# Moving the one-time weight products of a cross-attention from the projection stage into the first round of the self-attention, in a two-layer decoder kernel

**Profile.** How to read it: one execution, slowest core, us unless ns; L and a number is a source line. 1 busy time by engine, 2 the same in 40 slices (tenths; PEclk the granted TensorE clock), 3 DMA queues, 4 the chain that set the end, 5 groups by cost and what they waited for, 6 DMA issues and landing times. The chain is left out here.

```text
span 1169.5 us, 15801 instructions
## 1 busy us (share of the span) xinstructions
PE 923.4 (79%) x4764; PEld 688.6 (59%) x4764; DVE 616.2 (53%) x1494; ACT 360.0 (31%) x815; POOL 295.4 (25%) x379
## 2 busy tenths in 40 slices
PE   7658999879978999999989975667764748888740
PEld 6435555567856777878866753455543646666530
DVE  5746899624437755565413546686755312222255
ACT  3405666623324332222311212333331103333200
POOL 8301223201111311222110222031311551111176
PEclk9878999989989999999999996989886879999975
DMA  6742331060000000000009000000003122222133
GB/s 231 222 139 95 101 90 36 1 275 1 1 1 1 1 1 0 1 0 0 1 30 389 23 0 1 1 1 0 1 1 145 68 99 82 91 90 92 58 97 118
DMA packets 40705, 75.55 MB, mean 65 GB/s; under 512 B 5056, under 2 KB 32064, under 8 KB 39744
## 3 DMA queue, kind: packets, MB, share of 16 engines
q1 hardware_dynamic: 34240, 59.90, 15.2%
q0 software_dynamic: 6400, 14.82, 3.8%
HBM read 49.40 MB, written 25.17 MB: 64 GB/s over the span
## 5 line engine op out<-in xcount | busy, mean ns | idle before, releaser
L1142 PE MATMUL ff_u<-XT,pack 128*128 128x256 f32 (+1 forms) x640 | 147.0, 383 | 16.1 <-DVE ff_hidden L1328 15.3
L1142 PEld LDWEIGHTS ff_u<-XT,pack 128*128 128x128 f32 x640 | 118.7, 190 | 40.7 <-DVE ff_hidden L1328 24.6
L705 DVE TENSOR_REDUCE at_neg_max<-at_row 128x2 f32<-128x512 f32 x128 | 84.6, 676 | 35.2 <-PE at_row L533 34.9
L238 POOL TENSOR_SCALAR n_spread<-n_moments 128x2 f32<-128x2 f32 x40 | 9.0, 225 | 339.1 <-DVE n_moments L212 339.0
L1201 ACT ACTIVATE ff_act<-ff_u 128x256 f32<-128x256 f32 (+1 forms) x80 | 33.9, 427 | 167.9 <-PE ff_u L1142 167.8
L651 ACT ACTIVATE at_probs<-at_col 128x512 f32<-128x512 f32 x128 | 69.5, 595 | 52.0 <-PE at_col L548 51.8
L1165 PE MATMUL ff_y<-pack,ff_hidden 128*128 128x256 f32 x368 | 81.1, 380 | 1.9 <-DVE ff_hidden L1335 1.9
L2282 PE MATMUL ex_u<-pack,ex_x_t 128*128 x192 | 67.2, 473 | 16.2 <-issue 15.0
L1165 PEld LDWEIGHTS ff_y<-pack,ff_hidden 128*128 128x128 f32 x368 | 69.2, 190 | 11.7 <-DVE ff_hidden L1335 2.7
L1328 DVE TENSOR_TENSOR ff_hidden<-ff_act,ff_u 128x256 f32<-128x256 f32 x64 | 26.7, 417 | 76.0 <-ACT ff_act L1201 75.9
L2241 POOL DMA_DIRECT2D expert_out<-ex_y_sb x48 | 26.0, 542 | 125.7 <-ACT ex_y_sb L2326 125.7
(11 more groups left out here) (298 smaller groups left out, 1981.6 us busy)
## 6 DMA issues: line engine op xcount, KB each, us to landing
pack<-in_pack SPq DMA_DIRECT2D x1, 6424.0 KB, 19.7
sorted_rows<-zeros SPq DMA_DIRECT2D x1, 6144.0 KB, 35.5
ex_rows<-sorted_rows SPq DMA_DIRECT2D x48, 128.0 KB, 2.0
expert_out<-ex_y_sb POOLq DMA_DIRECT2D x48, 128.0 KB, 2.0
pack<-in_pack SPq DMA_DIRECT2D x1, 4352.0 KB, 13.5
m_down<-in_pack SPq DMA_DIRECT2D x1, 4096.0 KB, 12.9
parts_q<-ph_parts_q SPq DMA_DIRECT2D x8, 384.0 KB, 2.8
parts_k<-ph_parts_k SPq DMA_DIRECT2D x8, 384.0 KB, 3.6
```

What stands on the lines that cost most here:

```text
L705: eng.tensor_reduce(neg_max[:, t, G * g + 2 * pair:G * g + 2 * pair + 2], bank_row[:, 2 * pair:2 * pair + 2, :], AX.X, ALU.max, negate=Tru ...
L1142: last = eng.matmul(bank_u[u % 2][:, w, :], weights[:, i, col:col + P], c.XT[:, bass.ds(i * B * S + S * b.n, S)], start=i == 0, stop=i == ...
```

**Timings so far.**

| what | before |
|---|---|
| time, median of 3 runs | 1169.97 us (1168.68 to 1172.55) |
| the profiled execution | 1171.5 us, its span 1169.5 us |
| TensorE matmul busy | 923.4 us, 79% |
| VectorE busy | 616.2 us, 53% |
| ScalarE busy | 360.0 us, 31% |
| GpSimd busy | 295.4 us, 25% |
| mean DMA rate over the span | 65 GB/s |

**Task.**

```python
# first sublayer: 16 heads of 16 features
q, k, v = (split_heads(x @ w + b) for w, b in ((wq, bq), (wk, bk), (wv, bv)))
probs = softmax(einsum('bhqd,bhkd->bhqk', q, k) * scale)
ctx = einsum('bhqk,bhkd->bhqd', probs, v)
return ctx @ wo + bo
...
# second sublayer: keys and values from the cache (the context) and from x
q = x @ wq.T; k = concat(k_cache, x @ wk.T); v = concat(v_cache, x @ wv.T)
attn = softmax(einsum('bqd,bkd->bqk', q, k) * scale)
return einsum('bqk,bkd->bqd', attn, v) @ wo.T
```

**Modification.** The products are taken out of project_heads and cut into six pieces of four matmuls (fuse), one behind the row scores of each of the first six units of attention's first round. They go in turn to the two banks bank_y and bank_o, which nothing else uses in that round up to the bias row. Each piece from the third on waits until ScalarE has emptied the bank's last piece (keep_fuse), and the bias row waits for all six. The two products of 512 columns become four matmuls of 256 columns each; the number of multiplied columns is the same. The pack loads stay where they are.

```diff
@@ project_heads
-        bank_f = [c.psum(f"ph_f{n}") for n in range(4)]
-        pe_fuse, act_fuse = c.sem("ph_pe_fuse"), c.sem("ph_act_fuse")
...
                 laps(eng, [(project, (0,))], 2)
 
-                eng.wait_ge(c.in_fuse, 16 * 2)
-                for n, (left, right) in enumerate(((c.x0_q, c.x0_k), (c.x0_v, c.x0_o))):
-                    for j in range(DC):
-                        for i in range(DC):
-                            last = eng.matmul(bank_f[n][:, j * D:(j + 1) * D], left[:, i, j * P:(j + 1) * P], right[:, i, :],
-                                              start=i == 0, stop=i == DC - 1)
-                    last.then_inc(pe_fuse, 1)
-                for j in range(DC):
-                    for i in range(DC):
-                        last = eng.matmul(bank_f[2 + j][:, :], c.x0_q[:, i, j * P:(j + 1) * P], c.ctx_all[:, i, :],
-                                          start=i == 0, stop=i == DC - 1)
-                    last.then_inc(pe_fuse, 1)
-                for n in range(2):
-                    eng.wait_ge(act_fuse, n + 1)
-                    for m in range(2):
-                        at = (2 * n + m) * P
-                        for i in range(DC):
-                            last = eng.matmul(bank_f[n][:, m * D:(m + 1) * D], c.ctx_all[:, i, at:at + P], c.x0_o[:, i, :],
-                                              start=i == 0, stop=i == DC - 1)
-                    last.then_inc(pe_fuse, 1)
...
                 laps(eng, [(add_bias, (0,))], 2)
-
-                for n, dst in enumerate((c.x0_qk, c.x0_vo)):
-                    eng.wait_ge(pe_fuse, n + 1)
-                    eng.activation(dst[:, :, :], bank_f[n][:, :].rearrange("p (j d) -> p j d", j=DC), ACT.Copy).then_inc(act_fuse, 1)
-                for j in range(DC):
-                    eng.wait_ge(pe_fuse, 3 + j)
-                    eng.activation(c.x0_g[:, j, :], bank_f[2 + j][:, :], ACT.Copy).then_inc(act_fuse, 1)
-                for n in range(2):
-                    eng.wait_ge(pe_fuse, 5 + n)
-                    eng.activation(c.ctx_vo[:, 2 * n * D:2 * (n + 1) * D], bank_f[n][:, :], ACT.Copy).then_inc(act_fuse, 1)
@@ attention, TensorE
+                def fuse(b, n):
+
+                    if b.past(1) or n >= FUSES:
+                        return
+                    bank = (bank_y, bank_o)[n % 2]
+                    if n == 0:
+                        eng.wait_ge(c.in_fuse, 16 * 2)
+                    if n >= 2:
+                        eng.wait_ge(act_fuse, n - 1)
+                    for m in range(2):
+                        for i in range(DC):
+                            if n < 2:
+                                left, right = ((c.x0_q, c.x0_k), (c.x0_v, c.x0_o))[n]
+                                last = eng.matmul(bank[:, m, :], left[:, i, m * P:(m + 1) * P], right[:, i, :],
+                                                  start=i == 0, stop=i == DC - 1)
+                            elif n < 4:
+                                j = n - 2
+                                last = eng.matmul(bank[:, m, :], c.x0_q[:, i, j * P:(j + 1) * P], c.ctx_all[:, i, m * S:(m + 1) * S],
+                                                  start=i == 0, stop=i == DC - 1)
+                            else:
+                                at = (2 * (n - 4) + m) * P
+                                last = eng.matmul(bank[:, m, :], c.ctx_all[:, i, at:at + P], c.x0_o[:, i, :],
+                                                  start=i == 0, stop=i == DC - 1)
+                    last.then_inc(pe_fuse, 1)
+
                 def bias(b):
                     if not b.past(1):
+                        eng.wait_ge(act_fuse, FUSES)
...
                         if a and u == 5:
                             turn_max(a, 0)
+                        if a:
+                            fuse(a, u)
@@ attention, ScalarE
+                def keep_fuse(b, n):
+
+                    if b.past(1) or n >= FUSES:
+                        return
+                    bank = (bank_y, bank_o)[n % 2]
+                    dst = (c.x0_qk, c.x0_vo, c.x0_g[:, 0:1, :].rearrange("p j (m t) -> p (j m) t", m=2),
+                           c.x0_g[:, 1:2, :].rearrange("p j (m t) -> p (j m) t", m=2),
+                           c.ctx_vo[:, 0:2 * D].rearrange("p (m d) -> p m d", m=2),
+                           c.ctx_vo[:, 2 * D:4 * D].rearrange("p (m d) -> p m d", m=2))[n]
+                    eng.wait_ge(pe_fuse, n + 1)
+                    eng.activation(dst, bank[:, :, :], ACT.Copy).then_inc(act_fuse, 1)
...
                     for u in range(UNITS):
+                        if a:
+                            keep_fuse(a, u)
                         if b:
                             exp(b, u)
```

More of the change, by code:

```diff
@@ L512, in attention @@
         pe_y = c.sem("at_pe_y")
+        pe_fuse, act_fuse = c.sem("at_pe_fuse"), c.sem("at_act_fuse")
+        FUSES = 6
         pe_dve_bias, BIAS_TURNED, BIAS_READY = c.sem("at_pe_dve_bias"), 1, 2
```

**After the run.** The edit hardly moved the run time (+0.24%).

| what | before | after |
|---|---|---|
| time, median of 20 runs each | 1169.97 us (1167.30 to 1172.55) | 1172.82 us (1171.11 to 1175.76) |
| ratio to before, 95% interval | | 1.0024 (1.0015 to 1.0033) |
| span of the profiled execution | 1169.5 us | 1169.7 us |
| TensorE matmul busy, whole span | 923.4 us | 919.2 us |
| TensorE matmul busy, 57 to 65 us | 6.39 us | 0.17 us |

The kernel is slower by 2.85 us at the median, 0.24%: within 0.3%, but clear of the noise. The ratios given in this document are estimated apart from the medians and are not their quotients; the two differ by up to 0.1%. The two profiled executions lie close together (1171.5 and 1171.71 us) because that of before is high and that of after low among the runs of their kernels; so the cause is read from the stage of the change and not from the ends of the two spans.

The account below looks back on a forecast made before the run. The prediction took both changed stretches to be bound by transfers, not TensorE; its terms, -0.6 + 1 + 1 - 2.2, gave about -0.8 us, hence 1169.3 us, in a range of 1165.5 to 1173.0 us.

Parts of the forecast that it names:

- sum of -0.8 us: Whole kernel: -0.6 (projection end) + 1 (second half late) + 1 (fifth piece) - 2.2 (full clock) = about -0.8 us.
- Taking the products away: Projection stage: its end, set by last store and last product eviction, comes forward by only about 0.6 us.
- Four pieces of products: Attention's first round: 7.2 us of products use about 1.5 us of waits and the 7 us wait, nearly free.
- the cold TensorE: Start of attention: 1.2 GHz for some 4 us, about 2 us more cost, second half about 1 us late.
- The fifth piece: Attention's first round: delays the turned maxima by another 1 us.
- the sixth to hide in the wait for them: Attention's first round: the sixth piece hides in the wait for the turned maxima, which ended at 88.02 before.
- A TensorE kept at full clock: Stretch from 88.00 to 93.70 us, at clock 0.50 before: becomes 2 to 2.5 us shorter.
- The strongest way to a slower kernel: First round all at 1.2 GHz: six pieces cost 21 us, 9 hidden, time about 1178 us.

**Why the prediction failed: the product work was free, the order behind it was not.**

The prediction was 1169.3 us, slightly faster than the 1169.97 us before, from a sum of -0.8 us. The kernel took 1172.82 us, 2.85 us more than before. That is still inside the stated range (1165.5 to 1173.0 us) and within 0.3% as forecast, but only just inside, and by another mechanism than the one described, so it speaks for the width of the range and not for the reasoning. The main cause is one place in ScalarE's program. Attention takes the maxima of its row scores, TensorE turns (transposes) them, ScalarE copies them out of PSUM, and a DMA puts them back as operands of the column scores. In unit 5 of attention's first round the change puts the copy of the sixth product ahead of the copy of the first turned maxima. The maxima are turned by TensorE before the sixth product is made, but ScalarE waits 1.97 us for that product first, so they are copied at 83.52 us instead of 80.92, and the column scores start at 90.88 us instead of 88.02. From the start of the transposes to the column scores it was 7.52 us before and 10.10 us in the change.

- With the copies of the products put behind the others in each unit and TensorE's program untouched, the transposes-to-column-scores distance was 7.64 us again, the column scores started at 87.66 us, and the time was 1170.75 us against 1170.57 us of the kernel before on that chip. Beside the unedited change on a second chip the swap took 1173.01 us to 1170.35 us, and the distance from 10.14 to 7.33 us.
- With the old placement of the products and five idle ScalarE copies of 2.71 us in all ahead of the same copy, the column scores started at 91.06 us and the time was 1174.04 us against 1170.57 us. So the delay alone is enough to make the loss.

The Trainium skill says on its page "PSUM — Partial Sum Buffer", section "Engine vs sequencer instructions", that the queues of ScalarE, VectorE and GpSimd are "strict FIFO"; the 2.74 us between the start of the transposes and the copy of their result, with another copy's wait in between, agree.

Point by point:

- Taking the products away was to bring the projection stage's end forward by about 0.6 us: about right. From the stage's last store to the first DMA of attention it was 4.54 us before and 4.06 in the change, 0.48 us less (0.16 us against another profile with the products in the old place, which had 4.22). The first row scores started only 0.2 us earlier, at 64.83 us against 65.03, since the last store itself was issued 0.27 us later. In the time this term is not to be seen: with no products in either place it was 0.9996 of before (0.9982 to 1.0009).
- Four pieces of products were to be nearly free, and the cold TensorE to make the second half of the row scores about 1 us late: the mechanism was right and the size too large. TensorE was without a gap and at clock 0.52 from 65.00 to 70.95, longer than the 4 us expected; the first product took 3.62 us for its 8 records, twice what they take at the full clock (1.89), and yet the second half began only 0.18 us later, since there was more waiting to fill than reckoned, the 6.99 us wait for operands above all. In a second profile of the change it began at 76.95 us, earlier than before.
- The fifth piece was to delay the turned maxima by another 1 us, and the sixth to hide in the wait for them: this is the step that failed. The transposes started 0.28 us later, of which the fifth piece made 0.10, so it cost next to nothing. The sixth stands behind the transposes on TensorE and would hide there, but its copy stands ahead of theirs on ScalarE. The sum was made on TensorE's program alone; the order of ScalarE's was in the diff and was not laid beside it. The term that the sum had at nothing is 2.32 us, between the transposes and their copy, and with the 0.28 us ahead of it and the DMA behind it the column scores came 2.86 us late.
- A TensorE kept at full clock was to make the stretch from 88.00 to 93.70 us 2 to 2.5 us shorter: it didn't come about. The clock was 0.99 from 77.9 to 88.0 us, as forecast (0.67 before), but the late maxima left TensorE idle for 3.75 us, and it started the column scores at 1.2 GHz again (0.50 over the stretch). With the copies swapped that wait was 1.29 us, its first column scores took 0.61 us instead of 1.03, and the stretch had clock 0.70: a part of the gain. The first residual addition then stood at 126.36 us against 127.25 before, so about 0.9 us in the trace, in which an earlier start of the stage of about 0.7 us is contained; no gain in time is shown by both chips.
- The strongest way to a slower kernel, a TensorE held at 1.2 GHz through the first round, was the wrong one. The clock rose during the products (0.52 until 70.95, and four row scores in 0.60 us from 72.89 on). In the kernel without products it stayed at 0.50 throughout and no loss showed, though there no product filled the gaps; the case that was feared, all six products at half clock, did not occur in any run. Its price doesn't come out of its own terms either: 21 us less 9 hidden would be about 1182 us, not 1178.

What stays open: the size of the loss. It was 1.0024 (1.0015 to 1.0033) in the first measurement and 1.0006 (0.9991 to 1.0022) on the second chip, and in the profiles the delay of 2.9 us at the column scores was 3.1 us at the first residual addition but 0.9 us where the second sublayer starts (its first matmul at 242.7 us against 241.8). With a second profile of the change against one of the swapped order the difference was 2.1, 2.5 and 2.0 us at these three places, and the kernel with the delay alone was 3.0, 3.8 and 3.8 us later than the kernel before. So few profiles can't say whether later rounds took up a part or chance did. Whether the change loses against the kernel before on every chip is thus open; that it loses against its own swapped order, 2.8 us (0.9 to 4.7) on one chip, is not.

**What to carry to other kernels.**

Work that is moved into an idle gap of one engine brings a consumer with it on another. Lay the moved copy into that second engine's program too, and ask of each instruction behind it whether something critical now waits for a wait that isn't its own; a copy of one-time work belongs behind the copy that the next transfer hangs on. And before any such move, ask what ends the stage that is relieved: here a store landed only shortly before the last copy ended, and taking all 13.6 us of product matmuls out of it brought its end forward by 0.2 to 0.5 us.

**What the runs showed of the hardware.**

- TensorE at half clock showed no cost where transfers set the pace. In the kernel without products it had 15.1 us of matmul work in the 23.2 us from 64.8 to 88.0, all at 0.50 (the kernel before 10.94 us, at 0.83 and 0.67), and the times can't be told apart (0.9996, 0.9982 to 1.0009); that kernel had no products to make either, so a small cost may hide behind a small gain. Before a low granted clock is called a cause here, see whether TensorE also ends the waits of that stretch.
- A stage that the change doesn't touch varies by almost as much (2.5 us) as the change moved the time (2.85 us). From the first to the last weight load of the rounded attention's scores four profiles show 141.7 to 141.9 us (before, the change twice, the swapped order) and three others 144.3 (delay alone, no products, the swapped order again). They differ in TensorE's clock at its entrance, 0.68 to 0.72 in the four and 0.54 to 0.56 in the three: over 700 to 730 us

```profile
700.00:730.00 30.00, 15.21 (x43) 0.68 0.00 0
```

  with the swapped order in its first profile, and in its second

```profile
700.00:730.00 30.00, 15.88 (x37) 0.55 0.00 0
```

  The first four matmuls of the scores took 1.98 us in the one and 3.78 us in the other. Both are profiles of one kernel, so it isn't the change's doing, and it may be a part of the spread of several us within each kernel's runs; that was not tested.
